# A decoder layer on eight cores: the order of the first loads and of the bias lines

**Trace summary.** The page is one execution under the profiler, slowest core; times in us unless marked ns, Lnnn a source line. Parts: engine busy times, 40 slices in busy tenths (PEclk is TensorE's granted clock), DMA queues, the critical chain, the costliest instruction groups (busy, mean ns, idle before and its releaser), DMA issues.

```text
span 244.9 us, 4833 instructions; the slowest of 8 cores (238.6 to 244.9 us)
## 1 busy us (share of the span) xinstructions
PE 232.9 (95%) x1728; PEld 196.3 (80%) x1728; DVE 177.0 (72%) x446; ACT 166.5 (68%) x336; POOL 76.8 (31%) x138
## 2 busy tenths in 40 slices
PE   6889799999999999999999989999999999999995
PEld 6456678667566686859797578999999999999994
DVE  1686569668667464857988888888887888888642
ACT  3545439769577471567745137979999999999761
POOL 6376449967967650015545000000000000000000
PEclk9999869999999999999999999999999999999999
DMA  6559975626720019970000003644446372000001
GB/s 122 178 106 184 245 197 150 183 94 182 169 115 4 0 35 334 335 329 0 1 3 0 0 0 88 258 153 194 136 209 206 139 260 84 3 1 3 0 3 43
DMA packets 9559, 29.07 MB, mean 119 GB/s; under 512 B 3976, under 2 KB 5648, under 8 KB 8512
## 3 DMA queue, kind: packets, MB, share of 16 engines
q1 hardware_dynamic: 9264, 28.43, 37.4%
q10 hardware_dynamic: 272, 0.33, 0.6%
HBM read 28.43 MB, written 0.33 MB: 117 GB/s over the span
## 4 chain that ended last, share of the span: by engine, by line
PE 77%; DVE 6%; issue 5%; POOL 4%; ACT 3%; DMA 3%; SPq 0%; DVEq 0%; ACTq 0%; POOLq 0%
PE ps L1471 19%; PE ps L1486 18%; PE ps L523 11%; PE ps L498 5%; PE ps L537 5%; DMA w_qkv<-in_w_qkv_t 3%; PE ps L1451 2%; PE ps L565 2%; PE ps L1408 1%; PE ps L556 1%; PE ps L454 1%; PE ps L466 1%; PE ps L1327 1%; PE ps L1261 1%; PE ps L1277 1%
## 5 line engine op out<-in xcount | busy, mean ns | idle before, releaser
L665 DVE CUSTOM_DVE_ANT_0 biased<-ps,strip 128x512 f32<-128x512 f32 x64 | 41.7, 688 | 21.2 <-PE ps L498 19.2
L1471 PE MATMUL ps<-x_half,w_half 128*128 128x256 f32 x384 | 56.2, 282 | 0.5 <-ACT x_half L1223 0.5
L1471 PEld LDWEIGHTS ps<-x_half,w_half 128*128 128x128 f32 x384 | 49.9, 188 | 0.7 <-ACT x_half L1223 0.7
L300 POOL TENSOR_SCALAR biased<-biased,row_max 128x512 f32<-128x512 f32 x64 | 43.5, 693 | 19.4 <-DVE row_max L665 18.9
L1486 PE MATMUL ps<-w_half,h_hi 128*128 128x256 f32 x256 | 48.2, 281 | 0.1
L349 ACT ACTIVATE probs<-ps 128x1024 f32<-128x1024 f32 x32 | 32.4, 1026 | 22.8 <-PE ps L523 22.5
L1593 DVE TENSOR_TENSOR w_half<-w_raw,w_half 128x512 fp32r<-128x512 f32 x64 | 44.0, 688 | 1.0
L1744 DVE TENSOR_TENSOR h_lo<-ctxT,h_hi 128x256 fp32r<-128x256 f32 x64 | 27.2, 424 | 17.8 <-ACT h_hi L1236 16.9
L523 PEld LDWEIGHTS ps<-flip,biased 128*128 128x128 f32 x256 | 30.7, 146 | 11.0 <-POOL biased L300 7.2
L1486 PEld LDWEIGHTS ps<-w_half,h_hi 128*128 128x128 f32 x256 | 39.0, 188 | 0.6 <-issue 0.3
L523 PE MATMUL ps<-flip,biased 128*128 128x128 f32 x256 | 36.2, 283 | 0.5 <-ACT probs L349 0.5
(11 more groups left out here) (237 smaller groups left out, 310.1 us busy)
## 6 DMA issues: line engine op xcount, KB each, us to landing
w_raw<-in_w_exp SPq DMA_DIRECT2D x8, 2048.0 KB, 8.2
strip<-scratch_bias SPq DMA_DIRECT2D x16, 448.0 KB, 6.0
w_ffn<-in_w_ffn SPq DMA_DIRECT2D x1, 768.0 KB, 5.8
w_qkv<-in_w_qkv_t SPq DMA_DIRECT2D x1, 512.0 KB, 6.6
ctxT<-in_ctx_cols SPq DMA_DIRECT2D x1, 512.0 KB, 6.1
lin_v<-in_ctx_in SPq DMA_DIRECT2D x4, 128.0 KB, 3.2
x_in<-in_x SPq DMA_DIRECT2D x3, 128.0 KB, 3.9
w_key<-in_w_key SPq DMA_DIRECT2D x1, 257.0 KB
```

The source lines that it names most:

```text
L300: pool.tensor_scalar(biased[:, u % RING, :], biased[:, u % RING, :], -1.0, row_max[:, u % RING:u % RING + 1], ALU.mult, ALU.add).then_inc( ...
L665: dve.tensor_tensor_reduce(out=biased[:, step % RING, :], in0=ps[:, SCORE_BANKS[step % len(SCORE_BANKS)], :], in1=strip[:, h % STRIPS, at: ...
L1471: mm = pe.matmul(ps[:, n % ZR, 0:OWN], w_half[:, e % 2, wh, 0, c * HID + k * P:c * HID + (k + 1) * P], x_half[:, xh, c, :], start=(i == 0 ...
```

**Starting point.**

| what | value |
|---|---|
| time, median of 3 | 245.87 us (245.2 to 246.5) |
| profiled execution: its time, span of its slowest core (core 3) | 246.62 us, 244.9 us |
| spans of the eight cores | 238.6 to 244.9 us |
| TensorE busy, VectorE, ScalarE, GpSimd | 95%, 72%, 68%, 31% of the span |
| four bias products on TensorE | begin at 8.69 us, 1.10 us |
| bias lines' copy on ScalarE | begins at 11.39 us, 1.00 us |
| granted TensorE clock until 28 us | 1.00 |
| 28 to 30 us, 30 to 34 us, 34 to 40 us | 0.63, 0.50, 0.89 |
| 40 to 90 us | 1.00 |

**Task.**

```python
x = x + attn(layernorm(x), w_qkv, w_proj, b_proj, rel_bias_table)
x = x + xattn(layernorm(x), ctx_1024, ctx_1024, ...)
x = x + ffn(layernorm(x), ...)

def attn(x, w_qkv, w_proj, b_proj, rel_bias_table):
    q, k, v = split_heads(x @ w_qkv.T)                # 16 heads of 16
    scores = q @ k.T * 16 ** -0.5
    scores = scores + rel_bias_table[bucket(mem - ctx)].transpose(2, 0, 1)
    return (softmax(scores) @ v) @ w_proj.T + b_proj
```

**Patch.** The loads of x's tiles 0 and 2 stay in the queue of SyncE; tiles 1 and 3 are in ScalarE's queue. The one-hot matrix moves to SyncE's queue between the two parts of w_qkv, and the wait for w_qkv's value columns goes. GpSimd builds the picks (select) behind the first rounded piece, not behind the fourth. The bias products come behind the first q product, and their copy behind its high half on ScalarE. VectorE takes tile 2's statistics before it normalises tiles 0 and 1.

```diff
--- before.py
+++ after.py
@@ -212,7 +212,7 @@
         STACK_BANKS = ((0, 1, 2, 7), (0, 1, 2, 7), (2, 7, 3, 4), (2, 7, 3, 4))
         Q_HIGH, Q_LOW, K_HIGH, K_LOW = range(4)
         HIGH_BLOCKS, LOW_BLOCKS = (slice(0, 2), slice(1, 3)), (slice(2, 3), slice(0, 1))
-        WARM_UP = 10
+        WARM_UP = 8
 
         def projected(m):
 
@@ -224,14 +224,15 @@
             return (q_stack, k_stack)[b % 2][:, 4 * (b // 2):4 * (b // 2) + 4, :]
 
         def sync(sp):
-            for t in (0, 2, 3):
+            for t in (0, 2):
                 sp.dma_start(x_in[:, t, :], x[t * P:(t + 1) * P, :]).then_inc(x_loaded[t], 16)
-            for loaded, mine in ((qk_loaded, slice(0, 2 * CH)), (wv_loaded, slice(2 * CH, 3 * CH))):
-                sp.dma_start(w_qkv[:, :, mine], w_qkv_t[:, mine].rearrange("(c p) n -> p c n", p=P)).then_inc(loaded, 16)
-            sp.wait_ge(wv_loaded, 16)
+            sp.dma_start(w_qkv[:, :, 0:2 * CH], w_qkv_t[:, 0:2 * CH].rearrange("(c p) n -> p c n", p=P)).then_inc(qk_loaded, 16)
+            sp.dma_start(biased[0:BUCKETS, 1:3, :], onehot).then_inc(onehot_loaded, 16)
+            sp.dma_start(w_qkv[:, :, 2 * CH:3 * CH], w_qkv_t[:, 2 * CH:3 * CH].rearrange("(c p) n -> p c n", p=P)) \
+                .then_inc(wv_loaded, 16)
+            s.load_first(sp)
             for to, of in ((w_proj[:], w_proj_t.rearrange("(c p) n -> p c n", p=P)), (b_row[:], b_proj)):
                 sp.dma_start(to, of).then_inc(setup_loads, 16)
-            s.load_first(sp)
 
             def load_strip(h):
 
@@ -264,19 +265,22 @@
                 pool.wait_ge(picks_done, j + 1)
                 pool.affine_select(out=rows_of_head[:], in_=rows_of_head[:], compare_op=ALU.not_equal, fill=1.0, base=-2 * HD * j,
                                    pattern=[[-HD, 2], [-1, HD]], channel_multiplier=1).then_inc(picks_done, 1)
+            pool.memset(select[:].bitcast(F32), 0.0).then_inc(select_zero, 1)
+
+            def round_piece(n):
+                pool.wait_ge(qk_loaded if n < 3 else wv_loaded, 16)
+                pool.tensor_copy(qkv_piece(qkv_half[0], n), qkv_piece(w_qkv, n)).then_inc(qkv_high, 1)
+
             pool.wait_ge(ln_out, TT)
-            pool.wait_ge(qk_loaded, 16)
-            for n in range(4):
-                if n == 3:
-                    pool.wait_ge(wv_loaded, 16)
-                pool.tensor_copy(qkv_piece(qkv_half[0], n), qkv_piece(w_qkv, n)).then_inc(qkv_high, 1)
-            pool.memset(select[:].bitcast(F32), 0.0).then_inc(select_zero, 1)
+            round_piece(0)
             pool.wait_ge(select_zero, 1)
             pool.wait_ge(picks_done, 5)
             for i, blocks in ((Q_HIGH, HIGH_BLOCKS[0]), (Q_LOW, LOW_BLOCKS[0]), (K_HIGH, HIGH_BLOCKS[1]), (K_LOW, LOW_BLOCKS[1])):
                 count = blocks.stop - blocks.start
                 pool.tensor_copy(select[:, i, :].rearrange("p (a r d) -> p a r d", a=2, r=4)[:, :, blocks, :],
                                  rows_of_head[:].unsqueeze(2).to_broadcast([P, 2, count, HD])).then_inc(select_done, 1)
+            for n in range(1, 4):
+                round_piece(n)
             pool.memset(q_apart[:].bitcast(F32), 0.0).then_inc(apart_zero, 1)
             s.gate_sums_of(pool)
             s.constants(pool)
@@ -354,22 +358,24 @@
                         set_apart(h // 2 + 2, t - 2)
 
             act.dma_start(x_in[:, 1, :], x[P:2 * P, :]).then_inc(x_loaded[1], 16)
+            act.dma_start(x_in[:, 3, :], x[3 * P:4 * P, :]).then_inc(x_loaded[3], 16)
             act.dma_start(biased[0:BUCKETS, 0, 0:HEADS], rel_table).then_inc(table_loaded, 16)
-            act.dma_start(biased[0:BUCKETS, 1:3, :], onehot).then_inc(onehot_loaded, 16)
             act.preload_act_table_set("natural_log_exp_and_others")
+            act.wait_ge(setup_pool, 5)
+            rstd_of(0)
             act.wait_ge(table_loaded, 16)
             act.activation(table_half[0], biased[0:BUCKETS, 0, 0:HEADS], ACT.Copy).then_inc(table_split, 1)
-            act.wait_ge(setup_pool, 5)
-            rstd_of(0)
+            rstd_of(1)
+            copy_xT()
             act.wait_ge(onehot_loaded, 16)
             act.activation(onehot_r, biased[0:BUCKETS, 1:3, :], ACT.Copy).then_inc(onehot_rounded, 1)
-            rstd_of(1)
-            copy_xT()
-            act.wait_ge(bias_ps, 2)
-            act.activation(bias_rows[0:HEADS, :].rearrange("p (a n) -> p a n", a=2), ps[0:HEADS, 0:2, :], ACT.Copy) \
-                .then_inc(bias_line, 1)
-            act.wait_ge(bias_line, 1)
-            act.dma_start(bias_dram.ap(), bias_rows[0:HEADS, :]).then_inc(bias_stored, 16)
+
+            def copy_bias_lines():
+                act.wait_ge(bias_ps, 2)
+                act.activation(bias_rows[0:HEADS, :].rearrange("p (a n) -> p a n", a=2), ps[0:HEADS, 0:2, :], ACT.Copy) \
+                    .then_inc(bias_line, 1)
+                act.wait_ge(bias_line, 1)
+                act.dma_start(bias_dram.ap(), bias_rows[0:HEADS, :]).then_inc(bias_stored, 16)
 
             def copy_values(i):
                 act.wait_ge(v_ps, i + 1)
@@ -384,6 +390,7 @@
                     act.activation(stack_of(b)[:, j, :], ps[:, STACK_BANKS[b][j], :], ACT.Copy).then_inc(stack_act, 1)
 
             high_half(0)
+            copy_bias_lines()
             high_half(1)
             copy_stacks(0)
             high_half(2)
@@ -609,10 +616,11 @@
             pe.wait_ge(setup_pool, 4)
             keep_warm(WARM_UP)
             turn_x(range(2))
-            bias_lines()
+            keep_warm(2)
             turn_x(range(2, TT))
             keep_warm(3)
             qk_products(0)
+            bias_lines()
             qk_products(1)
             pe.wait_ge(bias_line, 1)
             pe.wait_ge(select_done, 4)
@@ -695,20 +703,28 @@
                                     ps[:, AV_HALF_BANKS[half], 0:HALF_ROWS]).then_inc(out_copied, 1)
                     attended(LAST, range(2 * half, 2 * half + 2), AV_HALF_BANKS[half], LAST + half)
 
-            for half in range(2):
-                pair = range(2 * half, 2 * half + 2)
-                for t in pair:
-                    dve.wait_ge(x_loaded[t], 16)
-                    dve.bn_stats(stats[:, t, :], x_in[:, t, :]).then_inc(ln_stats, 1)
-                for t in pair:
-                    dve.wait_ge(ln_stats, t + 1)
+            def statistics(t):
+                dve.wait_ge(x_loaded[t], 16)
+                dve.bn_stats(stats[:, t, :], x_in[:, t, :]).then_inc(ln_stats, 1)
+
+            def aggregates(tiles):
+                for t in tiles:
+                    dve.wait_ge(ln_stats, tiles[-1] + 1)
                     dve.bn_aggr(mv[:, t, :], stats[:, t, :]).then_inc(ln_mv, 1)
-                if half == 0:
-                    dve.wait_ge(table_split, 1)
-                    dve.tensor_tensor(table_half[1], biased[0:BUCKETS, 0, 0:HEADS], table_half[0].bitcast(F32), ALU.subtract) \
-                        .then_inc(table_split, 1)
-                for t in pair:
-                    normalise(t)
+
+            statistics(0)
+            statistics(1)
+            aggregates(range(2))
+            statistics(2)
+            normalise(0)
+            normalise(1)
+            statistics(3)
+            aggregates(range(2, TT))
+            dve.wait_ge(table_split, 1)
+            dve.tensor_tensor(table_half[1], biased[0:BUCKETS, 0, 0:HEADS], table_half[0].bitcast(F32), ALU.subtract) \
+                .then_inc(table_split, 1)
+            normalise(2)
+            normalise(3)
 
             def weights_low(n):
                 dve.wait_ge(qkv_high, n + 1)
@@ -857,9 +873,9 @@
 
     def load_first(self, sp):
         _, ctx_cols, gate_w, _ = self.inputs
-        sp.dma_start(self.ctxT[:], ctx_cols.rearrange("(c p) n -> p c n", p=P)).then_inc(self.ctx_loaded, 16)
         sp.dma_start(self.gate_raw[:], gate_w).then_inc(self.gate_loads, 16)
         sp.dma_start(self.gate_row[:], self.gate_bias).then_inc(self.gate_loads, 16)
+        sp.dma_start(self.ctxT[:], ctx_cols.rearrange("(c p) n -> p c n", p=P)).then_inc(self.ctx_loaded, 16)
 
     def load_second(self, sp):
         ctx_in, _, _, w_ffn_in = self.inputs
```

**Outcome.** Slower: a run takes 0.71% more time than it did.

Measured beside each other, the kernel before has a median of 244.75 us (22 runs) and the changed one 246.38 us (22 runs). The ratio is 1.0071, with a 95% interval of 1.0049 to 1.0094: the change makes the kernel slower by 0.7%. (Executions in which one die was disturbed, or that lie more than 1.5% above the fastest of their kernel, are left out of all ratios and counts of cores.) The profiled execution of the changed kernel has a time of 245.54 us and a span of 243.8 us on its slowest core, core 5. A single profiled execution does not show the difference: that of before had a span of 244.9 us. It shows what moved, and the times of many executions show the price.

A forecast was written before the change was run, and what follows sets the result against it. The first 28 us were taken as bound by two paths meeting at one wait, the bias strips' path deciding. Its terms, +1.6 - 1.6 = 0 on the strips with nothing else moving, gave 245.7 us, range 243.3 to 247.8.

The forecast's parts named there:

- The first path: Bias lines stored at 12.4 us, strips issued at 17.07, VectorE's copies, TensorE's next scores at 27.83; claimed to decide the time.
- The sum on the strips: Strips' issue: store starts 1.6 us later, but takes 3.0 us instead of 4.6 with empty queues; net 0.
- The normalised tiles: Last normalised tile, done at 9.82 us, about 1.0 us earlier, as x's tile 3 is no longer third in its queue.
- end the value products: TensorE about 1 us earlier than 26.2 us: tile earlier, 0.95 us gate-weight wait gone, 1.10 us of bias products added.
- TensorE's idle time ahead of the scores: Wait between value products and next scores, 1.64 us before, claimed to grow to some 2.5 us.
- TensorE's own path: Gate-weight wait, value products to 26.2 us, then idle until the scores; claimed to end about 1 us earlier and wait.
- nothing else of the chain before the scores' units moves: Start of the kernel up to the scores: apart from the strips' net 0, no change claimed.
- so the low clock stays: TensorE's clock of 0.50 after its idle stretch before the scores, claimed to remain as that stretch grows to some 2.5 us.
- strongest way to the other side: Bias lines' store stays at 4.6 us, strips come 1.6 us later, time 247.5 us; chance of slower 0.31.

**Why the prediction was right or wrong.**

The main cause of the 0.7% is the move of the bias lines behind the first q product. With that part alone, in the otherwise unchanged kernel, the time was 1.0075 of the kernel before (interval 1.0030 to 1.0119), against 1.0071 for the whole change. With the new orders but the old loads it was 1.0059 (1.0020 to 1.0099), so the loads are not the cause. Part of the loss, and perhaps most of it, does not come through the wait for a bias strip on which the forecast was built: with that wait taken out of both kernels, the slowest core was still 1.2 us longer in the changed one (241.1 and 242.3 us), against 1.4 us with it (243.1 and 244.5 us).

The forecast was no change, 245.7 us in a range of 243.3 to 247.8 us. The measured 246.38 us lies in the range, but against 244.75 us for the kernel before it is a loss of 0.7%, clear of the measurement, and so the forecast of no change was wrong. Its steps:

- *The first path decides: bias lines stored, strips read back, VectorE's copies behind head 1's strip, TensorE's second scores.* This wait is real and dear. With VectorE's copies ahead of that strip, the changed kernel went from 1.0071 to 0.9894 of the kernel before (0.9940 when measured again), and the kernel before to 0.9917 of itself. But both gain nearly the same (2.0 and 2.2 us on the slowest core), so it is at most a part of what separates them.
- *The sum on the strips, +1.6 us for a later store and -1.6 us for a faster one, came out near zero, with both terms too small.* Over the eight cores the store is issued 2.45 us later (12.51 to 14.96 us), and the time from its issue to the strips' issue falls by 2.23 us (4.15 to 1.92 us). The net is +0.2 us. That the two nearly cancel was not earned by the reason given, loads that come earlier: with the old loads and only the bias lines moved, that time was 2.1 us as well. The Trainium skill, DMA: Bandwidth & Descriptors, section "Anatomy of one DMA — SWDGE (gpsimd) path", states a fixed cost of about 2.0 us for setup and completion, fitted for GpSimd's queue; the 1.90 to 1.93 us of this 64 KB store, from ScalarE's queue, are close to it.
- *The normalised tiles were to come 1.0 us earlier.* They come 0.5 us earlier (mean of eight cores 9.58 to 9.05 us). The 2 KB bias table, now third in ScalarE's queue among all the loads, lands 6.2 us after its issue in place of 3.7 us, and ScalarE waits for it ahead of the second half of the norm.
- *TensorE was to end the value products about 1 us earlier.* The 0.95 us for the gate weights did go, and the bias products' 1.1 us in TensorE's busy stretch took it back: the value products end at 25.9 us on average, 26.0 us before.
- *TensorE's idle time ahead of the scores was to grow to 2.5 us.* It is 1.0 to 1.6 us, but on four cores of the profiled execution in place of two.
- *The step that failed: TensorE's own path gets about 1 us shorter, "nothing else of the chain before the scores' units moves", and "so the low clock stays".* It was worked out on one core, and that core had no early low clock. Five of the eight cores of the kernel before had one, between 8 and 18 us, and in the traces none of these waited for the gate weights, while two of the other three waited 0.95 and 1.08 us: the wait took up part of what the low clock cost. That wait is gone, and the bias products (1.1 us, 1.88 us on a core at low clock) take TensorE's time in its place. On a core at full clock the two make up for each other; on one with an early low clock nothing is left to take its delay up. With the wait for the strip out of both kernels, cores at full clock have the same span (239.6 us), cores with a mean clock of 0.9895 to 0.9955 go from 240.2 to 240.9 us, and cores below 0.9825, none of 88 before, are 3 of 72, at 243.4 us. In one of these that is traced, the low clock lasted to 18 us and the second scores began at 29.39 us, where they began at 27.65 us at the latest on the cores of the kernel before that did not wait for the strip, with and without the same edit.

The strips are now exposed to the early low clock as well. They go out 4.0 to 4.1 us behind ScalarE's copy of the q product on every core, where that distance was 1.2 to 4.3 us; on one core of the kernel before the bias lines were copied at 13.23 us, with the q product's copy only at 15.86 us, and it never waited. So a core that is slow at first now also has late strips, can stand idle for them, and can get a second low clock, which costs 2 to 3 us. Two cores of the changed kernel had both. This is read from the traces; as a loss stays without the wait, it can't be the whole of it.

The Trainium skill, TensorE: Matmul & The Clock Gate, section "HAM oscillation — how this bites in real kernels", tells that a matmul loop whose waits for DMA let the clock fall pays for it again at each wait. The traces agree in kind: two cores of the changed kernel had a low clock behind TensorE's idle time at 7 to 9 us and again behind the strip's wait. Of the twelve cores that waited 0.38 us or more for head 1's strip, in the profiled executions of the changed kernel, of the bias lines' move alone and of the changed kernel with the old loads, five had the late low clock. Of the eight cores with TensorE kept busy by unused products, and of sixteen whose copies go ahead of the strip, none had it.

What is not settled: how the loss divides. By the ratios to the kernel before, the two kernels without the wait differ by 0.23% (0.9917 and 0.9940, with intervals of 0.3 to 0.4% to either side), by their medians, beside each other, by 0.4% (243.10 and 244.13 us). That the bias products take the place of the gate weights' wait fits the rows and the classes of cores, but no run has the bias products back in their old place with the gate weights' wait gone. Nor is it shown why the early low clock can last to 18 us or longer in the changed kernel; the idle time of 2.1 us ahead of the second pair of turned tiles, the bias products and the two unused products that moved all belong to the part that was tested as one. The forecast's strongest way to the other side, a store that stays slow, did not happen; the loss came without it.

**What to carry to other kernels.**

On eight cores the time is that of the slowest, so a sum worked out on one core of one execution misses what the change does to the spread: look at every core of the profile. A wait that shows on the fast cores can be the reserve that takes up a delay on the slow ones. Work put in its place costs nothing on the first and its full time on the second. To ask whether a loss passes through a wait, take the wait out of both kernels and compare them directly: here both gained, and a difference stayed. And an engine that copies for two consumers should serve the one whose data is there before it waits for a load: with VectorE's copies ahead of its wait for a strip, both kernels ended 0.6 to 1.1% below the kernel before.

**What was not expected of the hardware.**

- A wait of 1.6 us did not always bring the low clock: TensorE's second scores came after a wait of VectorE for the strip of 1.63 us on one core of the kernel before, of 1.58 us on one of the changed kernel and of 1.82 us on one with the bias lines' move alone, with a clock of 1.00 behind them, while 1.61, 1.32 and 1.13 us on other cores were followed by 0.50 to 0.66.
- A store of 64 KB took from 2.8 to 5.0 us to release the strips in the kernel before, issued at 11.7 to 14.3 us with loads beside it, and 1.90 to 1.93 us on all eight cores of the changed kernel, issued at 14.0 to 16.3 us. With the loads of before and the bias lines moved it took 1.90 to 2.63 us, issued at 14.2 to 16.3 us.
- A load of 2 KB took 6.2 us when it was issued third in its queue, beside a longer run of loads in the other queue, and 3.7 us when it was issued second.
